# Moved joins, statistics and small vector steps in a two-layer mixture-of-experts and scan kernel

### Which function is being tuned?

```python
h = _layernorm(x, axis=-1) * (1 + cb) + sb
x = x + gb * _L0_ffn_ref(h, L0_ffn_gate_w, L0_ffn_w1, L0_ffn_w2)   # the experts of layer 0
...
h = _layernorm(x, axis=-1) * (1 + ca) + sa
x = x + ga * _L1_attn_ref(h, L1_attn_W_in, ...)                     # the scan of layer 1
```

```python
deltaA = jnp.exp(delta[..., None, None] * A[None, None])
deltaB_u = delta[..., None, None] * B_sel[:, :, None, :] * u[..., None]
def step(h, inp):
    a_t, bu_t, c_t = inp
    h = a_t * h + bu_t
    y_t = jnp.einsum('bdn,bn->bd', h, c_t)
    return (h, y_t)
```

### What was edited?

In the experts' plan the row statistics of the first batches' late tiles ("rows") move behind units 0 and 2, "ln" 2 and its followers one unit back, each "rank" one unit or pair back, to right ahead of "place" (for batch 1 behind "ln" 4); batches 2 and 3 are sent sooner; the gathers of batch 1 come three to six pairs sooner (20, 22, 24, 26 for 23, 26, 29, 32) and its sums at 28 and 33 instead of 33 and the end. `blocks_of` makes the last pair of each batch do one block on PE instead of two; DVE and ACT still run over the whole pair.

In the scan, batches 2 and 3 are prepared four groups later; the joins come later (batch 2 behind group 13 instead of 8, batch 3 behind group 31 instead of 28), their sums in halves two and three groups behind; the gathers of batch 3 start at group 14 instead of 11; "delta" (but batch 0's) becomes a small step; up to three small steps stand together at one place of a group, behind its first product and ahead of the second half, and none elsewhere.

```diff
@@ -1281,12 +1281,17 @@
+
+def blocks_of(q):
+
+    return 1 if q % PAIRS == PAIRS - 1 else 2
+
...
-SENT_AT = {1: (12, 14, 16, 18), 2: (0, 2, 5, 8), 3: (12, 15, 18, 21)}
+SENT_AT = {1: (12, 14, 16, 18), 2: (0, 2, 4, 7), 3: (11, 13, 15, 18)}
...
-    put(0, ("ln", 2))
-    put(1, ("score", 2), ("back", 2), ("ln", 3))
-    put(2, ("score", 3), ("back", 3))
+    put(0, ("rows", 0))
+    put(1, ("ln", 2))
+    put(2, ("score", 2), ("back", 2), ("ln", 3), ("rows", 1))
+    put(3, ("score", 3), ("back", 3))
...
-    put(7, ("flush",), ("rank", 1), ("weights", 1))
+    put(7, ("flush",), ("weights", 1))
+    put(8, ("rank", 1))
     put(8, ("place", 1))
...
@@ -1570,7 +1578,7 @@
-                    for j in range(2):
+                    for j in range(blocks_of(q)):
                         cols, to = slice((2 * (q % 2) + j) * P, (2 * (q % 2) + j + 1) * P), ps_up[q % 2][:, j, 0:2 * F0]
...
-                    for j in range(4):
+                    for j in range(2 * blocks_of(k)):
...
-                    for j in range(2):
+                    for j in range(blocks_of(q)):
                         at, to = bass.ds(expert[b][block + j], HID), ps_dn[:, 2 * (q % 2) + j, :]
...
@@ -2234,7 +2242,8 @@
-        return steps + [[]] * (NG - len(steps))
+        wait = 4 if b > 1 else 0
+        return [[]] * wait + steps + [[]] * (NG - len(steps) - wait)
...
-    for b, at in ((2, 8), (3, NG + 12)):
-        for i, step in enumerate((("join", b, 0), ("join", b, 1), ("sums", b), ("rstd1", b), ("dev1", b))):
-            joined.setdefault(at + max(i - 1, 0), []).append(step)
+    for b, at in ((2, 13), (3, NG + 15)):
+        joined.setdefault(at, []).extend([("join", b, 0), ("join", b, 1)])
+        for i, step in enumerate((("sums", b, 0), ("sums", b, 1), ("rstd1", b), ("dev1", b))):
+            joined.setdefault(at + 2 + i, []).append(step)
     for i in range(2 * TPB):
-        joined.setdefault(11 + i, []).insert(0, ("gather", 3, i))
+        joined.setdefault(14 + i, []).insert(0, ("gather", 3, i))
...
-        steps |= {17: [("back3", b, 0)], 18: [("back3", b, 1)], 22: [("count", b), ("place", b)]}
-        steps |= {24 + i: [("send", b, i)] for i in range(TPB)}
+        steps |= {17: [("back3", b, 0)], 18: [("back3", b, 1)], 22: [("count", b)], 23: [("place", b)]}
+        for i in range(TPB):
+            steps.setdefault(25 + i * 6 // 7, []).append(("send", b, i))
...
@@ -2593,12 +2604,13 @@
-            def between(steps=1):
+            def between(steps):
 
                 while steps and small:
                     if next(small[0], "none") == "none":
                         small.pop(0)
-                    steps -= 1
+                    else:
+                        steps -= 1
...
                 elif kind == "sums":
-                    b, = key
-                    e.wait_ge(act.sem, act.at["join", b, 1])
-                    row_stats(e, x, stats, mv, range(b * TPB, (b + 1) * TPB), row_chain)
+                    b, n = key
+                    tile = b * TPB + 4 * n
+                    e.wait_ge(act.sem, act.at["join", b, n])
+                    row_stats(e, x, stats, mv, range(tile, tile + 4), row_chain)
...
-                if kind == "delta":
+                if kind in ("count", "norm3") or kind == "send" and key[1] == 0 or kind == "norm" and key[0] > 1:
+                    between(1000)
+                if kind == "delta" and len(key) == 1:
+                    small.append(late_delta(e, *key))
+                elif kind == "delta":
                     b, cc = key[0], part(key)
                     e.wait_ge(act.sem, act.at[("soft",) + key])
-                    if b >= 2:
-                        e.wait_ge(y_pe.sem, y_pe.at[b - 2, NG // SET - 1])
...
                         if key[0]:
                             second_half(e, behind(*key, 1))
-                            between()
                         e.wait_ge(*b_ready(key[0]))
                         product(e, key, 0)
                     else:
                         product(e, key, 0)
-                        between()
+                        between(3)
                         second_half(e, behind(*key, 1))
-                    between()
                     first_half(e, key)
-                    between()
                     product(e, key, 1)
-                    between()
...
+        def late_delta(e, b):
+
+            e.wait_ge(act.sem, act.at["soft", b])
+            if b >= 2:
+                e.wait_ge(y_pe.sem, y_pe.at[b - 2, NG // SET - 1])
+            e.scalar_tensor_tensor(delta[b % 2][:, :], raw[:, :], 0.0, soft[:, :], ALU.max, ALU.add).then_inc(delta_dve.sem, 1)
+            yield
```

More of the change, by code:

```diff
@@ L1319, in experts_plan @@
     put(16, ("flush",), ("exp", 2), ("count", 2))
-    put(17, ("flush",), ("rank", 2), ("weights", 2), ("regs", 1))
+    put(17, ("flush",), ("weights", 2), ("regs", 1))
+    put(18, ("rank", 2))
     put(18, ("place", 2))
@@ L1329, in experts_plan @@
     put_among(6, ("flush",), ("rstd2",), ("exp", 3), ("count", 3))
-    put_among(7, ("flush",), ("rank", 3), ("weights", 3))
-    put_among(8, ("place", 3), ("regs", 2))
-    put_among(12, ("flush",), ("fine2",))
+    put_among(7, ("flush",), ("weights", 3))
+    put_among(8, ("rank", 3), ("regs", 2))
+    put_among(8, ("place", 3))
+    put_among(11, ("flush",), ("fine2",))
     put_among(14, ("norm2", 0), ("mod", 1))
@@ L1341, in experts_plan @@
             put_among(q, ("send", b, 2 * m), ("send", b, 2 * m + 1))
-    put_among(23, ("gather", 0, 0))
-    put_among(26, ("gather", 0, 1))
-    put_among(28, ("gain", 0, 0))
-    put_among(29, ("gather", 1, 0))
-    put_among(31, ("gain", 0, 1))
-    put_among(32, ("gather", 1, 1))
-    put_among(33, ("sum", 0))
+    put_among(20, ("gather", 0, 0))
+    put_among(22, ("gather", 0, 1))
+    put_among(24, ("gain", 0, 0), ("gather", 1, 0))
+    put_among(26, ("gain", 0, 1), ("gather", 1, 1))
+    put_among(28, ("sum", 0))
+    put_among(30, ("gain", 1, 0), ("gain", 1, 1))
+    put_among(33, ("sum", 1))
     plan = [("rstd", 0), ("norm", 0), ("norm", 1), ("out", 0), ("ln", 0), ("w", 0), ("score", 0), ("scale", 0), ("ln", 1), ("w", 1), ("score", 1),
-            ("route", 0), ("exp", 0), ("out", 1), ("weights", 0), ("tr", 0), ("tr", 1), ("w", 2), ("norm", 2), ("norm", 3), ("scale", 1),
-            ("rows", 0), ("rows", 1)]
+            ("route", 0), ("exp", 0), ("out", 1), ("weights", 0), ("tr", 0), ("tr", 1), ("w", 2), ("norm", 2), ("norm", 3), ("scale", 1)]
     for k in range(UNITS0):
@@ L1373, in experts_plan @@
     plan += [("htr", pairs - 1), ("dn", pairs - 2), ("dn", pairs - 1)]
-    return plan + [("gain", 1, 0), ("gain", 1, 1), ("sum", 1)]
+    return plan
 def experts(nc, sems, a, x, x_again, attn_t, wo, stats, mv, mod_t, gates, gate, iota, ident, eps, slots_zero, sorted_in, sorted_out, marks, past, slot, h_t, later, later_in,
```

### What did one profiled run look like?

The page is one execution under the profiler, slowest core; times in us unless marked ns, Lnnn a source line. Parts: engine busy times, 40 slices in busy tenths (PEclk is TensorE's granted clock), DMA queues, the critical chain, the costliest instruction groups (busy, mean ns, idle before and its releaser), DMA issues. The chain is left out here.

```text
span 1856.6 us, 26879 instructions
## 1 busy us (share of the span) xinstructions
PE 1501.4 (81%) x8726; PEld 1038.1 (56%) x8726; DVE 1162.2 (63%) x2569; ACT 802.7 (43%) x1382; POOL 1351.5 (73%) x1162
## 2 busy tenths in 40 slices
PE   5799999999999999999999988888865554256970
PEld 3455565755656756566665666788632321136960
DVE  6866766575666666666666314655489889952224
ACT  2245444354444354443354433344586565323320
POOL 5588988798898788887888763435558648658476
PEclk7799999999999999999999998999988876767995
DMA  6333334241132122213112030124365445415332
GB/s 175 73 81 80 69 80 93 55 86 43 35 70 54 30 66 47 57 35 81 35 35 69 13 84 1 48 80 111 107 169 141 120 114 136 107 36 174 97 87 85
DMA packets 126481, 146.65 MB, mean 79 GB/s; under 512 B 15864, under 2 KB 84876, under 8 KB 126344
## 3 DMA queue, kind: packets, MB, share of 16 engines
q1 hardware_dynamic: 119176, 130.60, 28.4%
q0 software_dynamic: 7168, 14.34, 2.7%
HBM read 65.24 MB, written 29.42 MB: 51 GB/s over the span
## 5 line engine op out<-in xcount | busy, mean ns | idle before, releaser
L838 DVE CUSTOM_DVE_ANT_0 ring<-ring,mask 128x128 f32<-128x128 f32 (+7 forms) x512 | 383.7, 769 | 186.7 <-PE ring L700 186.3
L924 ACT ACTIVATE prob<-ring 128x512 f32<-128x512 f32 x576 | 315.2, 597 | 295.5 <-PE ring L715 292.0
L978 POOL TENSOR_TENSOR acc<-acc,prob 128x512 f32<-128x512 f32 x272 | 353.0, 1298 | 72.1 <-ACT prob L924 48.2
L731 PE MATMUL ps_o<-prob,v 128*64 128x256 f32 x2304 | 282.0, 387 | 4.1 <-issue 3.8
L700 PE MATMUL ring<-k,x 128*128 128x512 f32 (+3 forms) x768 | 250.3, 406 | 37.3 <-ACT prob L924 22.0
L714 PE MATMUL ring<-x,k 128*128 128x512 f32 x576 | 258.3, 449 | 24.6 <-DVE neg_m L838 15.4
L715 PE MATMUL ring<-x,k 128*128 128x512 f32 x576 | 228.8, 397 | 0.0
L700 PEld LDWEIGHTS ring<-k,x 128*128 128x128 f32 x768 | 136.6, 197 | 144.8 <-ACT prob L924 49.9
L731 PEld LDWEIGHTS ps_o<-prob,v 128*64 128x64 f32 x2304 | 154.4, 137 | 106.2 <-issue 38.4
L975 POOL TENSOR_TENSOR acc<-prob 128x512 f32<-128x512 f32 x144 | 185.2, 1286 | 8.2 <-ACT prob L924 6.9
L945 POOL TENSOR_TENSOR other<-other,sin 128x512 f32<-128x512 f32 x96 | 136.3, 1420 | 56.9 <-DVE other L817 56.3
(11 more groups left out here) (390 smaller groups left out, 2958.0 us busy)
## 6 DMA issues: line engine op xcount, KB each, us to landing
x<-other SPq DMA_DIRECT2D x256, 128.0 KB, 2.3
m_x_rep<-u_mem SPq DMA_DIRECT2D x59, 512.0 KB, 4.6
x<-rot SPq DMA_DIRECT2D x128, 128.0 KB, 2.3
sorted_in<-zeros SPq DMA_DIRECT2D x3, 1548.0 KB, 10.6
e_sorted<-sorted_in SPq DMA_DIRECT2D x18, 258.0 KB, 3.4
sorted_out<-e_hid SPq DMA_DIRECT2D x18, 256.0 KB, 2.3
slots_in<-zeros SPq DMA_DIRECT2D x2, 2048.0 KB, 8.7
slots_out<-wo SPq DMA_DIRECT2D x16, 256.0 KB, 2.5
```

The source lines that it names most:

```text
L731: mm = e.matmul(ps_o[s * D:(s + 1) * D, qb % 2 * 2 * P:(qb % 2 + 1) * 2 * P], v[g % 2][:, kb, :], prob[i % NPROB][:, s * 2 * P:(s + 1) * 2 ...
L838: e.tensor_tensor_reduce(ps, ps, mask_1[:, SEQ - n:SEQ], 1.0, -3.0 * NEG, ALU.add, ALU.min, neg_m[g % 2][:, c, h, qb % QPC:qb % QPC + 1]). ...
L924: e.activation(prob[i % NPROB][:, :], banks(("s2",) + key, BANK), ACT.Exp, scale=-1.0).then_inc(s2_exp.sem, 1)
L978: e.tensor_tensor(total[:, :], total[:, :], tile[:, :], ALU.add).then_inc(summed.sem, 1)
```

### What were the times without the change?

| | us |
|---|---|
| runs | 1859.28, 1853.66, 1858.51; median 1858.51 |
| the profiled execution | 1858.37, with a span of 1856.6 |
| busy in the span | PE 1501.4, DVE 1162.2, ACT 802.7, POOL 1351.5 |
| experts, dense units | 1118.6 to 1203 |
| experts, sorted pairs | 1203.7 to 1328.6 |
| scan, its 64 groups | 1351.1 to 1635.2 |

### What did the forecast say?

PE was taken to bound the experts and dense units, DVE the scan. Experts -18.3 and scan -11.6 made -29.9 us against the profiled 1858.4: forecast 1828, range 1811 to 1848.

### What happened to the run time?

Faster: a run takes 1.1% less time than it did.

The changed kernel takes 1838.61 us (median; 1835.64 to 1840.38), against 1858.89 (1853.66 to 1860.07) for the kernel before in the same comparison: a ratio of 0.9885, 95% interval 0.987 to 0.990, 20 us less. Measured again beside other kernels it gave 0.9896 (0.9877 to 0.9915). The forecast was 1828 with a range of 1811 to 1848: direction and range held, the gain was two thirds of the 30 us forecast.

The account below looks back on a forecast made before the run.

Parts of the forecast that it names:

- Opening and rank 1: Dense units: two PE gaps and the slow clock behind them go, -7.5 us; PE's waits at rank 1 likewise, -5.6.
- no PE wait over 1 us: Sign in the profile after: at the first two dense units PE has no wait longer than 1 us.
- Rank 2: Experts: PE's 1.86 us wait goes but returns as a longer wait for pair 0's blocks; net 0, +1 for clock.
- Half pairs: Last pair of each batch: 9 matmuls fewer on PE, 1.2 us each; -2.4 for two pairs, the third at the end.
- The end: Last pair's shorter "dn" and the moved statistics of the last tiles on DVE: -1.9 us, bounds -0.8 and -2.5.
- Small steps: Scan, DVE: at the new place small steps mostly avoid waiting out POOL's multiplication, -10.9 us, bounds 3 and 15 saved.
- The rival of three steps each hitting a new multiplication: Scan: each of some 20 places pays 1.2 us, so small steps gain nothing; 1839 us in all, chance 0.12.
- Waits: Scan, DVE: old waits go, 19.9 us (12.1 join's copies, 5.9 count, two small); new ones at batch starts and elsewhere, 19.2.
- rival 1: Scan: waits for `b_in` are small, join's products hide behind the gathers' landing; scan about -24, 1816 us, chance 0.17.
- Rival 2: Gains mostly absorbed by POOL's chains of sends and gathers: scan 0, experts only 12; 1846 us, chance 0.16.
- wrong if the groups still take 4.4 us each: Sign against the prediction: the scan's groups still taking 4.4 us each after the change.

### Why was the prediction right, and where 10 us went?

**Opening and rank 1** were sized nearly right: -7.5 was 7.3 by the kernel that undoes it, and the stretch to pair 0 came out at -12.1 for the -13.1 of the two terms. x's last addition comes 12.5 us sooner, and the way from it to pair 0 takes 0.4 longer. Short waits that the sum put at nothing remain: 1.1 at the first turn, which just breaks "no PE wait over 1 us", and 0.8 at the rank. The slow clock behind the gaps was a real part of it: 0.57 and 0.66 before, 1.00 in the same stretches now.

**Rank 2.** "Net 0, and +1 for the clock behind a longer gap": pair 0 comes at the same distance with rank 2 at either place, so the mechanism was right. Pairs 0 and 1 take 7.8 us in the profiled execution and up to 9.2 in other traces with the wait of 6 us, for 7.5 before, so +1 lies within what was measured, +0.2 to +1.7. Whether the move costs more is open. The time with rank 2 back is 4 to 7 us less, while the traces place 0.3 to 1.8 us of it behind the wait; the rest of their difference lies where the clock falls later, which varies as much without any change. By the times the move of rank 2 is better left out as long as the chain stands.

**Half pairs.** I priced 9 matmuls at the mean of the stage, 2.4 us for two pairs of "PE-bound work", and 0.6 for half of the last "dn". The traces show 1.1 and 0.9. A pair is a loop over PE, ACT, DVE and PE, and part of PE's saving only lengthened its idle time (its waits for turned rows, L1584, are 9.6 us, and 8.5 with whole pairs). **The end:** of the 1.3 for the moved statistics 0.7 can be seen: PE's first product of the scan starts 1.30 us behind the end of the last "dn" in every kernel with the statistics moved, and 1.97 in the two without. From there to the first group it takes 20.3 to 24.2 us among kernels whose code there is alike, so what becomes of the 0.7 in the time isn't shown. (The sum's own terms here, half of 1.13 and all of 0.86 + 0.38, give 1.8 and not 1.9.)

**Small steps.** -10.9 was forecast, and counted as the prediction counts it (51 steps and three deltas, without their overlaps) -9.8 was measured: 28.2 to 18.4. (The 20.4 of an expectation above adds whole lengths with their overlaps and can't be set against 28.2.) The mechanism and the size were right. The place is right too: shifting it past one instruction costs 22 us, and the four old places 6.6. POOL was expected to end its product just as DVE comes, on 2.32 us against 2.36; in 16 of the 19 places with small steps the first one took 0.16 to 0.29 us. The exceptions, for which the sum had 5, came to about 6: 2.84 us behind the two products of "y", 1.34 and 0.69 at second steps and 0.83 and 0.47 at first steps, and one late delta at 2.33 where the others took 1.33 and 1.22. The rival of three steps each hitting a new multiplication is excluded: the second and third mostly are free (168 and 171 ns). That the time came out at its 1839 is chance.

The Trainium skill, "SBUF — State Buffer", "Who interferes with whom", gives the stretching of small steps beside POOL's instructions as a lock held for a whole instruction; the runs agree for steps with two inputs in SBUF, and for the 128x8 subtraction with one (L2705, 1344 ns at its old place). Not every step with one input pays: at 1563.01, inside POOL's product of 1562.17 to 1564.52, a reduction (L1113) took 0.21 us, and the comparison of two tiles behind it (L1116) 1.34, to the product's end. The 128x1024 delta took 1195 ns in the mean right behind the second half, where it starts just ahead of POOL, and POOL's product beside it took 3.02 to 3.25 us instead of 2.36: there DVE had come first and POOL waited. That fits the rule in the same section of the Trainium skill that whoever issues first has the ports for the whole instruction.

**Waits.** The 12.1 for the join's copies and the 5.9 for the count went as a whole; of the two small ones (19.9 with them) the 0.4 went, but the 1.5 of the statistics for a batch's output stayed and is 2.3 now. The new ones were forecast at 19.2 and are 20.7: `b_in` 6.1, 7.9 and 2.9 for 4.6, 9.0 and 2.4, those statistics 2.3 (L2799 is the output's copy, not the join's), the late delta 1.5, neither of which I had listed, and nothing for the join's statistics and "place", for which I had 1.2 and 2. For batch 2 the seven traces with this scan show 7.9 to 10.4, so 9.0 was a good estimate of it; the join took PE 5.4 us, the figure for a full clock. A cost that I had put at nothing is the short idle time between dependent steps that stand side by side, some 0.04 us each: DVE's idle times under 0.15 us add up to 1.8 us in the groups, for 0.5 before. The step of rival 1 that failed is "hide behind the gathers' landing": ACT stood at the join's copies with `b_in` behind them. Rival 2's full absorption didn't come: the groups are 7.6 us shorter, not 0. The prediction's own test, "wrong if the groups still take 4.4 us each", was passed narrowly: 4.33 us from group to group, for 4.45 before and 4.27 by the sum.

Of the 10 us that are missing, the stretches place 7.8: 1.0 in the dense units, 1.3 in the sorted pairs (half pairs 1.0, the rest the clock), 1.5 at the end, and 4.0 in the scan: small steps and deltas 1.1, the long waits 1.4, the short idle times 1.3, the row statistics themselves 0.2. The other 2 to 3 lie between the profiled execution of 1835.64 us and the median of 1838.61; runs of one kernel differ by as much, in the opening and in where the clock falls.

### What carries over to other kernels?

In this scan a small step with two inputs in SBUF on DVE cost what POOL had left of its instruction; put such steps, as many together as there are, where POOL is about to end, and look for the places at which POOL goes on at once: one step there cost 2.84 us, sixteen others 0.16 to 0.29. Before a mean is taken as the price of each instruction of a line, list the instructions: 803 ns were one of 2.84 us and four short ones. A wait that a reordering removes comes back at the next fixed chain: look for that chain's start (here POOL, idle 17 us ahead of its sends) before pricing the gain. When two moves are made together, such as the sums away from the join and the join itself, undo each alone: here the first removed a wait and the second cost 12 us.

### What did the hardware show that I had not expected?

Two traces of the changed kernel show 121.6 and 123.4 us for the same pairs: the clock fell at other places (pairs 0 and 1 in 7.8 and 9.2 us, pairs 8 and 9 in 8.1 and 11.1, pairs 6 and 7 in 8.6 and 7.0, pairs 16 and 17 in 9.8 and 8.2). Behind a single wait of 6 us the clock was 0.56 to 0.73 for the next 10 us in eight traces; behind one of 2.9 us it was 0.66; with the waits spread as 1.9, 1.1 and 0.6 it was 0.83, and without a wait there 1.00.
